# Nine identity products in two waits of the opening, and context units of group one ahead of the turned keys, in an eight-core decoder block

## The chip, the cores and the metric

The kernel runs as one program on all eight cores of one Trainium2 chip. Two cores share one batch of four: each computes what both need, and writes the 128 tokens of its own tile. Nothing is exchanged between cores. The metric is the device time in microseconds (us) of the slowest core. Engines are named as the profile names them: PE is TensorE, ACT ScalarE, DVE VectorE, POOL GpSimd, SP SyncE. A difference within 0.2% (0.8 us here) is about what a measurement of this kernel cannot tell from no change.

## The reference

Three sublayers, each followed by a layer norm of the residual sum. `_div_clamp_fp8` clips, rounds to bfloat16 and then to fp8.

```python
x = _layernorm(x + attn(x))     # gated slot attention, 16 heads, two scans over 256 tokens
x = _layernorm(x + xattn(x, ctx_2048))
x = _layernorm(x + ffn(x))      # Hadamard rotation, int8 activations, ternary weights

# xattn: 8 groups of 2 heads, head size 128
ln_out = _ln(x, ln_w, ln_b)
q  = _ln(fp8_linear(ln_out, wq));   k = _ln(fp8_linear(ln_out, wk));   v = fp8_linear(ln_out, wv)
core = softmax(q @ k.T) @ v                       # over 256 tokens
qx = _ln(fp8_linear(ln_out, wqx))
kx, vx = split(ctx_2048 @ w_kv_x.T);  kx = _ln(kx)    # over 1601 context rows
xout = softmax(qx @ kx.T) @ vx
return fp8(concat(core, xout) / smooth) @ wproj.T * scale
```

## The kernel before

`program` runs three parts one after the other: `attention_abc`, `attention_two` and `feed_forward`. The change touches `attention_two` alone. Each engine has its instructions in an order written out by hand, and semaphores hold an engine until another has delivered. All engines are in order, so a wait holds all that stands behind it.

`attention_two` has an **opening**, then a loop over the eight groups `g` (0 to 7), then a **tail** on PE after the loop. Work of group `f` (= `g + 1`) is prepared while group `g` is attended to. Group 0 and most of group 1 are prepared in the opening. fp32 products are split in a high and a low part: `three` issues three products (L139 to L141) and `exact` two (L146, L147). The steps are these, with their code names:

- A **context unit** `x_projected(f, m)`, m = 0 to 3: keys and values of 512 context rows (the last unit is 65 rows) for group f, 24 products (6 for the last). ACT empties it in `x_drained` (L1017 square, L1018 copy to `kx_raw`, L1019 copy to `vx`); DVE sums the squares (`x_stats`), POOL takes roots (`x_roots`), DVE scales the keys (`x_normed`, L1229, in two halves).
- **Turned keys** `x_turned(f, i)`, i = 0, 1 (L1529): the scaled keys transposed through the identity; ACT copies the high part (L1074), DVE subtracts the low part (`x_split`, L1235).
- **Own and key inputs** `inputs(f)`: queries of the own tile from `xq_own`, then keys and values from `xq_all`. In group 0 the first half waits for the fp8 rounding of `xq_own`, the second for that of `xq_all`, both on DVE (L686 to L698). DVE norms them (`first_inputs`, `first_inputs_normed`), PE turns them (`qk_turned`, L1520), and ACT and DVE copy and split the result (`qk_split`).
- **First values** `first_values`: the values of group 0 with the second rounding of `xq_all`. **Self scores** `self_scores`, `self_exp`, `self_normed`, `self_turned`: attention over own tokens.
- The weights of a group are split by `high_group` on ACT (L738) and `low_group` on POOL (L744), the part "ctx" (context keys and values, 128x512) and the part "own" (128x1536).
- In the loop: `scores(g, n, i)` (head n, half i), `row_max` on DVE (L1294, joined in L1298), `cross_exp` on ACT (L1086), `probs_turned(g, m)` on PE (L1581, unit m), `probs_copied` on ACT (L1101), `cross_values(g, m)` on PE (L1600). The sums of a row reach PE as `rsum_diag` (L1313) in `sums_spread` (L1590, L1591), and ACT copies them in `sums_copied` (L1129); the first `cross_values` waits for this copy.

PSUM results live in five slots (0 to 2 of two banks, 3 and 4 of one). The list `order` says which use follows which in a slot, and PE waits until the previous use is emptied. An identity product is a matmul of the identity with itself whose result nobody reads:

```python
def fill_array(pe, ident, out, n):
    for _ in range(n):
        pe.matmul(out, ident[:], ident[:], start=True, stop=True)
```

## Time and profile before

| what | us |
|---|---|
| median of three runs (range) | 411.18 (411.01 to 411.76) |
| the profiled execution, its time | 410.69 |
| its span, on its slowest core (core 6) | 408.9 |
| spans of the eight cores | 407.2, 408.7, 408.0, 408.3, 408.6, 407.6, 408.9, 407.2 |
| PE busy on core 6 | 370.2 (91% of the span) |
| DVE / ACT / POOL busy on core 6 | 273.6 / 250.6 / 225.8 |

The span runs from the first to the last instruction of a core; the time of the execution is 1.8 us more. All times in the text are from the start of core 6's span. `attention_two` begins at about 124 us on it and ends at about 383 us; the opening is over at about 160 us.

### The profile page before, as it was taken

Reading aid. Unit: us, or ns where it says so; the run is one execution under the profiler, and the core shown is the slowest. Engines: PE = TensorE matmul, PEld = TensorE weight load, DVE = VectorE, ACT = ScalarE, POOL = GpSimd, SP = SyncE. Lnnn points to the kernel's source line nnn. Section 1 sums busy time; section 2 is a strip of 40 time slices with the busy share of each in tenths; the row PEclk is TensorE's granted clock in tenths of the full one; section 3 lists DMA queues with packets and bytes.
Section 4 is the critical chain, followed back from the end, with each engine's and each line's share of the span. In section 5 each row is a group of like instructions: output and inputs, shape, how many; then the busy total and the mean of one; then the engine's idle time right before and its main releaser. Section 6 shows DMA issues by size and latency. Waiting matters only on the chain. (4 is left out here: it accounts for less than half of the span.)

```text
span 408.9 us, 6924 instructions; the slowest of 8 cores (407.2 to 408.9 us)
## 1 busy us (share of the span) xinstructions
PE 370.2 (91%) x2594; PEld 344.7 (84%) x2594; DVE 273.6 (67%) x603; ACT 250.6 (61%) x449; POOL 225.8 (55%) x214
## 2 busy tenths in 40 slices
PE   1998899999787788899999999999999999988794
PEld 1988788898687677799999999999999999978773
DVE  2175776879667788848668669669669566553554
ACT  3436346373323754887797797787978988574032
POOL 2434848667514376566666666666576566632130
PEclk9999999999899899999999999999999999998998
DMA  7840271611002204004205107001321310010000
GB/s 211 253 156 0 95 283 41 209 50 53 0 2 77 95 0 192 15 2 142 117 1 204 56 0 238 22 0 54 134 79 47 128 38 16 2 51 2 0 2 13
DMA packets 7520, 31.47 MB, mean 77 GB/s; under 512 B 2112, under 2 KB 2368, under 8 KB 5184
## 3 DMA queue, kind: packets, MB, share of 16 engines
q1 hardware_dynamic: 7488, 31.04, 22.2%
q8 instruction: 21, 0.34, 0.3%
q14 instruction: 11, 0.09, 0.1%
HBM read 30.90 MB, written 0.13 MB: 76 GB/s over the span
## 5 line engine op out<-in xcount | busy, mean ns | idle before, releaser
L139 PE MATMUL b_slot<-wb_hi,ctx_features_hi 128*128 128x256 f32 (+1 forms) x208 | 62.1, 298 | 2.1 <-ACT v_self L1041 1.1
L140 PE MATMUL b_slot<-wb_lo,ctx_features_hi 128*128 128x256 f32 (+1 forms) x208 | 58.6, 282 | 0.0
L141 PE MATMUL b_slot<-wb_hi,ctx_features_lo 128*128 128x256 f32 (+1 forms) x208 | 58.2, 280 | 0.0
L1600 PE MATMUL b_slot<-pT,vx 128*128 128x256 f32 (+1 forms) x208 | 50.4, 381 | 0.2 <-ACT pT L1101 0.2
L744 POOL TENSOR_TENSOR wb_lo<-wb_raw,wb_hi 128x512 fp32r<-128x512 f32 (+1 forms) x16 | 39.4, 2464 | 17.2 <-DVE q_lo L1282 7.6
L1600 PEld LDWEIGHTS b_slot<-pT,vx 128*128 128x128 f32 (+1 forms) x208 | 38.5, 192 | 4.3 <-ACT pT L1101 0.5
L1294 DVE TENSOR_REDUCE mxp<-b_slot 128x1 f32<-128x800 f32 (+1 forms) x32 | 31.0, 987 | 15.9 <-PE b_slot L141 15.8
L139 PEld LDWEIGHTS b_slot<-wb_hi,ctx_features_hi 128*128 128x128 f32 (+1 forms) x208 | 38.5, 185 | 2.8 <-ACT v_self L1041 1.2
L1086 ACT ACTIVATE probs_cross<-b_slot,mxx 128x800 f32<-128x800 f32 (+1 forms) x32 | 29.4, 925 | 17.5 <-DVE mxx L1298 17.1
L140 PEld LDWEIGHTS b_slot<-wb_lo,ctx_features_hi 128*128 128x128 f32 (+1 forms) x208 | 38.3, 184 | 0.6
L141 PEld LDWEIGHTS b_slot<-wb_hi,ctx_features_lo 128*128 128x128 f32 (+1 forms) x208 | 38.5, 185 | 0.0
L1017 ACT ACTIVATE kx_sq<-b_slot 128x512 f32<-128x512 f32 (+1 forms) x32 | 16.5, 516 | 33.7 <-PE b_slot L141 33.7
L936 POOL TENSOR_TENSOR rx<-ssq,neg_half 128x8 f32<-128x8 f32 (+1 forms) x16 | 22.6, 1412 | 25.8 <-DVE ssq L1215 25.3
L1101 ACT ACTIVATE pT<-b_slot 128x1024 f32<-128x1024 f32 (+1 forms) x32 | 26.9, 865 | 5.5 <-PE b_slot L1581 5.5
L1581 PE MATMUL b_slot<-ident,probs_cross 128*128 128x128 f32 (+1 forms) x208 | 27.6, 279 | 1.6 <-ACT probs_cross L1086 1.6
L139 PE MATMUL b_slot<-kx_hi,q_hi 128*128 128x400 f32 x64 | 26.1, 408 | 0.8 <-ACT probs_cross L1086 0.8
L1581 PEld LDWEIGHTS b_slot<-ident,probs_cross 128*128 128x128 f32 (+1 forms) x208 | 24.4, 144 | 2.9 <-issue 1.9
L717 POOL TENSOR_SCALAR wb_raw<-wb_raw,head_scale 128x256 f32<-128x256 f32 x48 | 22.9, 497 | 3.4 <-DVE head_scale L501 3.4
L1229 DVE TENSOR_TENSOR kx_raw<-kx_raw,rx 128x1024 f32<-128x1024 f32 (+2 forms) x24 | 17.1, 740 | 11.1 <-POOL rx L936 11.1
L280 POOL TENSOR_TENSOR w_vg_lo<-vg_raw,w_vg_hi 128x2048 fp32r<-128x2048 f32 x4 | 18.2, 4542 | 11.1 <-ACT w_vg_hi L332 11.1
L1235 DVE TENSOR_TENSOR kx_lo<-b_slot,kx_hi 128x1024 fp32r<-128x1024 f32 (+1 forms) x16 | 15.8, 990 | 12.7 <-ACT kx_hi L1074 12.7
L1221 DVE TENSOR_REDUCE ssq<-kx_sq 128x4 f32<-128x512 f32 (+1 forms) x32 | 18.4, 577 | 7.6 <-ACT kx_sq L1017 7.6
(325 smaller groups left out, 1152.7 us busy)
## 6 DMA issues: line engine op xcount, KB each, us to landing
wb_raw<-dram_w_group SPq DMA_DIRECT2D x8, 1024.0 KB, 9.4
vg_raw<-dram_abc_vg SPq DMA_DIRECT2D x4, 1024.0 KB, 7.6
wp_raw<-dram_w_proj SPq DMA_DIRECT2D x8, 512.0 KB, 4.5
sqk_raw<-dram_abc_sqk SPq DMA_DIRECT2D x3, 768.0 KB, 5.8
wo_raw<-dram_abc_wo SPq DMA_DIRECT2D x4, 512.0 KB, 4.8
ff_raw<-dram_w_gate SPq DMA_DIRECT2D x2, 1024.0 KB, 6.9
ff_raw<-dram_w_up SPq DMA_DIRECT2D x2, 1024.0 KB, 7.1
ff_raw<-dram_w_down SPq DMA_DIRECT2D x2, 1024.0 KB, 6.8
```

Source lines behind the costliest of these rows:

```text
L139: pe.matmul(out, lh, rh, start=first, stop=False, **kw)
L140: pe.matmul(out, lh, rl, start=False, stop=False, **kw)
L141: return pe.matmul(out, ll, rh, start=False, stop=last, **kw)
L717: last = pool.tensor_scalar(heads, heads, wb["head_scale"][:, kd, j:j + 1], 1.0, ALU.mult, ALU.mult)
L744: pool.tensor_tensor(wb["w"][1][:, :, heads], wb["raw"][g % 2][:, :, heads], wb["w"][0][:, :, heads].bitcast(F32), ALU.subtract).then_inc( ...
L936: pool.tensor_tensor(rx[:, t0:t1], ssq[:, t0:t1], neg_half[:, 0:t1 - t0], ALU.pow).then_inc(s["x_rms"], 1)
L1086: sl.release(act.activation(probs_x[:, n, k0:k1], score_view(g, n, i), ACT.Exp, bias=mxx[:, n:n + 1], accum_out=smp[:, n, i:i + 1]), "C", ...
L1101: sl.release(act.activation(pT[m % 2][0:r, 0:n].rearrange("p t n -> p (t n)"), flat(at("T", g, m))[0:r, 0:n * 2 * P], ACT.Copy), "T", g, m)
L1221: dve.tensor_reduce(ssq[0:r, t0:t0 + n], kx_sq[m % 2][0:r, 0:n], AX.X, ALU.add).then_inc(s["x_summed"], 1)
L1294: dve.tensor_reduce(mxp[:, n, i:i + 1], score_view(g, n, i), AX.X, ALU.max).then_inc(s["max_part"], 1)
L1581: last = pe.transpose(ps[0:r, (i * HPG + n) * P:(i * HPG + n + 1) * P], probs_x[:, n, t * P:t * P + r], ident[:])
L1600: last = pe.matmul(at("OX", g)[:, 0, 0:2 * P], vx[g % 2][0:r, t], pT[m % 2][0:r, i], start=t == 0, stop=t == CT - 1)
```

## The change

It does four things, all in `attention_two`.

1. Five calls of the identity product stand ahead of the wait for `xq_own` in `inputs(0)`, four ahead of the wait for `xq_all`.
2. In the opening, `x_projected(1, 0)` moves ahead of `x_turned(0, 0)`, and `x_projected(1, 1)` ahead of `x_turned(0, 1)`. For that ACT makes the "ctx" high part before it drains units 2 and 3 of group 0, POOL splits it once the rounding is done, DVE takes the statistics of the inputs before it scales the keys, and ACT drains unit (1, 0) before it copies the turned keys. POOL's "own" low part comes ahead of `first_value_weights`.
3. `first_values` moves from the opening into group 0, behind `scores(0, 0, 1)`, with its ACT copy; `x_normed(1, 0)` moves into group 0 on DVE. In group 0 PE turns the first probabilities before it spreads the sums, and does `cross_values(0, 0)` before it turns the second unit; ACT copies the first unit before the sums.
4. In the tail PE turns the second unit of group 7 before it spreads the sums.

```diff
@@ -809,5 +809,5 @@
         small = lambda *use: order.append((use, 4))
-        for use in (("X", 0, 0), ("X", 0, 1), ("HT",), ("X", 0, 2), ("P", 0), ("XT", 0, 0), ("X", 1, 0), ("QK", 0), ("XT", 0, 1), ("X", 1, 1), ("X", 1, 2)):
+        for use in (("X", 0, 0), ("X", 0, 1), ("HT",), ("X", 0, 2), ("P", 0), ("X", 1, 0), ("XT", 0, 0), ("QK", 0), ("X", 1, 1), ("XT", 0, 1), ("X", 1, 2)):
             big(*use)
-        small("X", 0, 3), small("SS", 0), small("V", 0), small("X", 1, 3)
+        small("X", 0, 3), small("SS", 0), small("X", 1, 3), small("V", 0)
         for g in range(GROUPS):
@@ -967,2 +967,3 @@
             x_roots(0, 0)
+            pool.wait_ge(s["rounded"], 10)
             low_group(pool, wb, 1, "ctx")
@@ -970,7 +971,6 @@
             x_roots(0, 1)
-            first_value_weights()
-            pool.wait_ge(s["x_normed"], 2)
             low_group(pool, wb, 1, "own")
-            self_normed(0)
+            first_value_weights()
             x_roots(1, 0)
+            self_normed(0)
             x_roots(1, 1)
@@ -1133,15 +1133,16 @@
             inputs_rounded()
+            sl.wait_full(act, "X", 0, 3)
+            high_group(act, wb, 1, "ctx")
             x_drained(0, 2)
             x_drained(0, 3)
-            high_group(act, wb, 1, "ctx")
             sl.wait_full(act, "P", 0)
             high_group(act, wb, 1, "own")
-            x_turned(0, 0)
+            sl.wait_full(act, "XT", 0, 0)
             x_drained(1, 0)
+            x_turned(0, 0)
             qk_turned(0)
             x_turned(0, 1)
-            self_exp(0)
             x_drained(1, 1)
+            self_exp(0)
             x_drained(1, 2)
-            first_values_copied()
             x_drained(1, 3)
@@ -1161,2 +1162,4 @@
                     self_exp(g)
+                else:
+                    first_values_copied()
                 cross_exp(g, 0)
@@ -1178,4 +1181,7 @@
                     break
-                sums_copied(g)
+                if g:
+                    sums_copied(g)
                 probs_copied(g, 0)
+                if g == 0:
+                    sums_copied(g)
                 output_weights(g)
@@ -1242,2 +1248,3 @@
                     dve.bn_stats(qk_stats[:, n], heads[n])
+                x_stats(0, 2)
                 sl.wait_full(dve, "P", 0)
@@ -1382,6 +1389,5 @@
             round_fp8_finish(dve, y_all[:, 0], e_all[:, 0], wide_all[:, 0], xq_all[:, 0], s["rounded"], 5)
-            x_normed(0, 0)
             first_heads = first_inputs()
-            x_stats(0, 2)
             x_stats(0, 3)
+            x_normed(0, 0)
             first_inputs_normed(first_heads)
@@ -1390,12 +1396,11 @@
             x_stats(1, 0)
-            self_max(0)
-            x_split(0, 1)
             qk_split(0)
-            self_sum(0)
+            x_split(0, 1)
+            x_stats(1, 1)
+            self_max(0)
             round_fp8_halfway(dve, y_all[:, 1], e_all[:, 1], s["rounded_v"], 0)
             round_fp8_finish(dve, y_all[:, 1], e_all[:, 1], wide_all[:, 1], xq_all[:, 1], s["rounded_v"], 0)
-            x_stats(1, 1)
+            self_sum(0)
             own_tokens(1, x_res, picked, x_own[:, 0])
             x_stats(1, 2)
-            x_normed(1, 0)
             x_stats(1, 3)
@@ -1412,2 +1417,3 @@
                 if g == 0:
+                    x_normed(1, 0)
                     x_normed(1, 1)
@@ -1481,2 +1487,3 @@
                 if f == 0:
+                    fill_array(pe, ident, ps[:, 0, 0:P], 5)
                     pe.wait_ge(s["rounded"], 5)
@@ -1487,2 +1494,3 @@
                     m.then_inc(s["first_qk"], 1)
+                    fill_array(pe, ident, ps[:, 1, 0:P], 4)
                     pe.wait_ge(s["rounded"], 10)
@@ -1622,10 +1630,9 @@
             inputs(0)
-            x_turned(0, 0)
             x_projected(1, 0)
+            x_turned(0, 0)
             qk_turned(0)
+            x_projected(1, 1)
             x_turned(0, 1)
             self_scores(0)
-            x_projected(1, 1)
             x_projected(1, 2)
-            first_values()
             x_projected(1, 3)
@@ -1641,2 +1648,4 @@
                 scores(g, 0, 1)
+                if g == 0:
+                    first_values()
                 if g:
@@ -1660,4 +1669,8 @@
                     projected(g - 1)
-                sums_spread(g)
+                if g:
+                    sums_spread(g)
                 probs_turned(g, 0)
+                if g == 0:
+                    sums_spread(g)
+                    cross_values(g, 0)
                 if project:
@@ -1671,3 +1684,4 @@
                     x_projected(f, 2)
-                cross_values(g, 0)
+                if g:
+                    cross_values(g, 0)
                 if project:
@@ -1684,4 +1698,4 @@
             probs_turned(GROUPS - 1, 0)
-            sums_spread(GROUPS - 1)
             probs_turned(GROUPS - 1, 1)
+            sums_spread(GROUPS - 1)
             cross_values(GROUPS - 1, 0)
```

On ACT, in the opening, these instructions stand in a row before, from the high part "ctx" (128x2x256) to the exponentials of the self scores:

```order
L738 ACTIVATE wb_hi<-wb_raw 128x2x256
L738 ACTIVATE wb_hi<-wb_raw 128x2x768
L1074 ACTIVATE kx_hi<-b_slot 128x1024
L1017 ACTIVATE kx_sq<-b_slot 128x512
L1018 ACTIVATE kx_raw<-b_slot 128x512
L1019 ACTIVATE vx<-b_slot 128x512
L1067 ACTIVATE q_full<-b_slot,ln_params 128x256
L1068 ACTIVATE qk_self<-b_slot,ln_params 128x256
L1069 ACTIVATE qk_self<-b_slot 128x256
L1074 ACTIVATE kx_hi<-b_slot 128x577
L1079 ACTIVATE probs_self,sms<-b_slot,mxs 128x256 x2
```

and these of the change, from the high part "own" (128x2x768) on:

```order
L738 ACTIVATE wb_hi<-wb_raw 128x2x768
L1017 ACTIVATE kx_sq<-b_slot 128x512
L1018 ACTIVATE kx_raw<-b_slot 128x512
L1019 ACTIVATE vx<-b_slot 128x512
L1074 ACTIVATE kx_hi<-b_slot 128x1024
L1067 ACTIVATE q_full<-b_slot,ln_params 128x256
L1068 ACTIVATE qk_self<-b_slot,ln_params 128x256
L1069 ACTIVATE qk_self<-b_slot 128x256
L1074 ACTIVATE kx_hi<-b_slot 128x577
L1017 ACTIVATE kx_sq<-b_slot 128x512
L1018 ACTIVATE kx_raw<-b_slot 128x512
```

The high part "own" (128x2x768) is now followed by the three instructions that drain context unit (1, 0), and only then by the copy of the turned keys, `kx_hi` 128x1024; the drain of unit (1, 1) now stands ahead of the self exponentials.

On PE in group 0, from the spread sums to the second `cross_values`, this stands before:

```order
L1590 MATMUL b_slot<-rsum_diag,ones_r 128x256
L1591 MATMUL b_slot<-rsum_diag,ones_r 128x256
L1581 MATMUL b_slot<-ident,probs_cross 128x128 x16
L1600 MATMUL b_slot<-pT,vx 128x256 x4
L1520 MATMUL b_slot<-ident,qk_raw 128x128 x6
L1600 MATMUL b_slot<-pT,vx 128x256 x4
L1581 MATMUL b_slot<-ident,probs_cross 128x128 x8
```

and this of the change (its lines are numbered 8 higher):

```order
L1589 MATMUL b_slot<-ident,probs_cross 128x128 x8
L1598 MATMUL b_slot<-rsum_diag,ones_r 128x256
L1599 MATMUL b_slot<-rsum_diag,ones_r 128x256
L1608 MATMUL b_slot<-pT,vx 128x256 x4
L1589 MATMUL b_slot<-ident,probs_cross 128x128 x8
L1528 MATMUL b_slot<-ident,qk_raw 128x128 x6
L1608 MATMUL b_slot<-pT,vx 128x256 x4
```

The 16 turns of the probabilities are now 8, the sums, the four calls of `cross_values(0, 0)` (eight instructions in the profile), and 8 more.

On PE in the tail, from `self_values(7)` on, this stands before (L1565 is `self_values`):

```order
L1565 MATMUL b_slot<-sT,v_self 128x256 x2
L1581 MATMUL b_slot<-ident,probs_cross 128x128 x8
L1590 MATMUL b_slot<-rsum_diag,ones_r 128x256
L1591 MATMUL b_slot<-rsum_diag,ones_r 128x256
L1581 MATMUL b_slot<-ident,probs_cross 128x128 x8
L1600 MATMUL b_slot<-pT,vx 128x256 x4
L1581 MATMUL b_slot<-ident,probs_cross 128x128 x8
```

and this of the change:

```order
L1573 MATMUL b_slot<-sT,v_self 128x256 x2
L1589 MATMUL b_slot<-ident,probs_cross 128x128 x16
L1598 MATMUL b_slot<-rsum_diag,ones_r 128x256
L1599 MATMUL b_slot<-rsum_diag,ones_r 128x256
L1608 MATMUL b_slot<-pT,vx 128x256 x4
L1589 MATMUL b_slot<-ident,probs_cross 128x128 x8
```

The second eight turns have moved ahead of the two products that spread the sums.

## Rows read from the trace of the kernel before

**Rows 1.** Windows of core 6, opening, loop and tail: busy by engine, PEclk the granted clock

```profile
core 6: us, PE busy (x) PEld busy (x) DVE busy (x) ACT busy (x) POOL busy (x), PEclk, DMA share, GB/s
136.00:140.00 4.00, 1.19 (x8) 1.01 (x8) 3.66 (x8) 4.00 (x11) 0.00 (x0) 1.00 0.00 0
140.00:142.00 2.00, 1.95 (x9) 1.96 (x10) 1.93 (x5) 0.00 (x0) 1.92 (x1) 0.54 0.01 4
173.19:366.00 192.81, 192.01 (x1346) 182.18 (x1346) 133.95 (x335) 152.49 (x287) 123.41 (x125) 1.00 0.19 68
366.00:370.00 4.00, 1.79 (x11) 1.61 (x12) 2.20 (x10) 2.95 (x7) 0.00 (x0) 0.86 0.30 117
370.00:374.00 4.00, 4.00 (x21) 3.68 (x20) 1.27 (x5) 1.41 (x2) 1.34 (x2) 0.72 0.01 4
```

**Rows 2.** The same view of core 3, one stretch of the tail

```profile
366.00:370.00 4.00, 1.14 (x9) 0.86 (x8) 2.27 (x10) 3.36 (x7) 0.00 (x0) 1.00 0.42 131
```

**Rows 3.** Timeline, TensorE in the opening: start, length, engine, line, idle and releaser

```profile
137.57 0.36 PE L146 MATMUL b_slot<-wb_hi,xq_own 128*128 128x256 f32 x1 [1.61 <-DVE xq_own L698]
140.05 0.50 PE L146 MATMUL b_slot<-wb_hi,xq_all 128*128 128x256 f32 x1 [1.29 <-DVE xq_all L698]
147.26 0.85 PE L1520 MATMUL b_slot<-ident,qk_raw 128*128 128x128 f32 x6 [0.69 <-DVE qk_raw L1259]
```

**Rows 4.** Timeline, TensorE: six calls of the identity product in the tail

```profile
380.04 1.50 PE L153 MATMUL b_slot<-ident 128*128 128x128 f32 x12
```

**Rows 5.** Timeline, GpSimd and VectorE: the low part and a neighbour

```profile
140.08 2.20 POOL L744 TENSOR_TENSOR wb_lo<-wb_raw,wb_hi 128x512 fp32r<-128x512 f32 x1 [4.72 <-ACT wb_hi L738]
...
205.16 1.30 POOL L744 TENSOR_TENSOR wb_lo<-wb_raw,wb_hi 128x512 fp32r<-128x512 f32 x1
...
139.91 1.22 DVE L1229 TENSOR_TENSOR kx_raw<-kx_raw,rx 128x1024 f32<-128x1024 f32 x1
```

**Rows 6.** Timeline, ScalarE in the opening

```profile
143.77 1.03 ACT L1074 ACTIVATE kx_hi<-b_slot 128x1024 fp32r<-128x1024 f32 x1 [0.20 <-PE b_slot L1529]
146.60 0.60 ACT L1017 ACTIVATE kx_sq<-b_slot 128x512 f32<-128x512 f32 x1 [1.81 <-PE b_slot L141]
```

**Rows 7.** Two windows and one timeline row: VectorE up to the second joined maximum

```profile
147.03:149.63 2.60, 1.30 (x10) 1.12 (x11) 2.60 (x5) 2.41 (x6) 1.26 (x3) 1.00 0.00 0
150.82:166.41 15.59, 13.69 (x102) 13.27 (x101) 13.71 (x26) 7.46 (x19) 9.21 (x12) 1.00 0.35 136
...
152.10 0.70 DVE L1280 CAST q_hi<-q_full 128x256 fp32r<-128x256 f32 x1
```

**Rows 8.** Timeline, ScalarE then TensorE in group 0

```profile
166.44 0.93 ACT L1086 ACTIVATE probs_cross<-b_slot,mxx 128x800 f32<-128x800 f32 x1 [1.27 <-DVE mxx L1298]
...
171.45 0.44 ACT L1129 ACTIVATE rsum_rows<-b_slot 128x256 f32<-128x256 f32 x1
172.11 1.02 ACT L1101 ACTIVATE pT<-b_slot 128x1024 f32<-128x1024 f32 x1 [0.23 <-PE b_slot L1581]
...
173.98 1.01 ACT L1101 ACTIVATE pT<-b_slot 128x1024 f32<-128x1024 f32 x1
...
171.04 1.93 PE L1581 MATMUL b_slot<-ident,probs_cross 128*128 128x128 f32 x16
173.19 1.99 PE L1600 MATMUL b_slot<-pT,vx 128*128 128x256 f32 x8 [0.22 <-ACT pT L1101]
...
175.68 1.89 PE L1600 MATMUL b_slot<-pT,vx 128*128 128x256 f32 x8
```

**Rows 9.** Timeline, TensorE in the tail

```profile
366.75 1.06 PE L1581 MATMUL b_slot<-ident,probs_cross 128*128 128x128 f32 x8 [1.55 <-ACT probs_cross L1086]
369.28 0.55 PE L1590 MATMUL b_slot<-rsum_diag,ones_r 128*128 128x256 f32 x1 [1.46 <-DVE rsum_diag L1313]
...
369.85 1.91 PE L1581 MATMUL b_slot<-ident,probs_cross 128*128 128x128 f32 x8
...
373.63 1.04 PE L1581 MATMUL b_slot<-ident,probs_cross 128*128 128x128 f32 x8
```

More of the change, by code:

```diff
@@ L970, in _ @@
             x_roots(0, 1)
+            low_group(pool, wb, 1, "own")
             first_value_weights()
-            pool.wait_ge(s["x_normed"], 2)
-            low_group(pool, wb, 1, "own")
+            x_roots(1, 0)
             self_normed(0)
-            x_roots(1, 0)
             x_roots(1, 1)
@@ L1133, in _ @@
             inputs_rounded()
+            sl.wait_full(act, "X", 0, 3)
+            high_group(act, wb, 1, "ctx")
             x_drained(0, 2)
             x_drained(0, 3)
-            high_group(act, wb, 1, "ctx")
             sl.wait_full(act, "P", 0)
             high_group(act, wb, 1, "own")
+            sl.wait_full(act, "XT", 0, 0)
+            x_drained(1, 0)
             x_turned(0, 0)
-            x_drained(1, 0)
             qk_turned(0)
             x_turned(0, 1)
+            x_drained(1, 1)
             self_exp(0)
-            x_drained(1, 1)
             x_drained(1, 2)
-            first_values_copied()
             x_drained(1, 3)
@@ L1382, in _ @@
             round_fp8_finish(dve, y_all[:, 0], e_all[:, 0], wide_all[:, 0], xq_all[:, 0], s["rounded"], 5)
+            first_heads = first_inputs()
+            x_stats(0, 3)
             x_normed(0, 0)
-            first_heads = first_inputs()
-            x_stats(0, 2)
-            x_stats(0, 3)
             first_inputs_normed(first_heads)
@@ L1390, in _ @@
             x_stats(1, 0)
+            qk_split(0)
+            x_split(0, 1)
+            x_stats(1, 1)
             self_max(0)
-            x_split(0, 1)
-            qk_split(0)
-            self_sum(0)
             round_fp8_halfway(dve, y_all[:, 1], e_all[:, 1], s["rounded_v"], 0)
             round_fp8_finish(dve, y_all[:, 1], e_all[:, 1], wide_all[:, 1], xq_all[:, 1], s["rounded_v"], 0)
-            x_stats(1, 1)
+            self_sum(0)
             own_tokens(1, x_res, picked, x_own[:, 0])
             x_stats(1, 2)
-            x_normed(1, 0)
             x_stats(1, 3)
@@ L1622, in _ @@
             inputs(0)
+            x_projected(1, 0)
             x_turned(0, 0)
-            x_projected(1, 0)
             qk_turned(0)
+            x_projected(1, 1)
             x_turned(0, 1)
             self_scores(0)
-            x_projected(1, 1)
             x_projected(1, 2)
-            first_values()
             x_projected(1, 3)
@@ L1684, in _ @@
             probs_turned(GROUPS - 1, 0)
+            probs_turned(GROUPS - 1, 1)
             sums_spread(GROUPS - 1)
-            probs_turned(GROUPS - 1, 1)
             cross_values(GROUPS - 1, 0)
```

## The prediction

> **What bounds the kernel now.** First comes the view by windows. From 173 us to 366 us PE is busy 192.0 of 192.8 us, so there only PE's own work counts, and whatever starts the loop earlier should end it earlier. Ahead of it and behind it PE waits: it works 1.19 of the four us from 136, and 1.79 of the four from 366. After both stretches the clock row reads low (0.54 over 140 to 142, 0.72 over 370 to 374): TensorE has fallen from 2.4 to 1.2 GHz for part of the window, having worked little before [rows 1]. Next I read the timeline of PE in the opening for what ended its waits: the rounded own tokens (1.61 us), all tokens (1.29), the normed inputs (0.69) [rows 3]. Then I read the timelines of the engines that PE waits for: POOL's low part, ACT's copies, DVE's row of short steps [rows 5 to 8]. Last comes the tail, where PE waits 1.55 us for the last exponentials and 1.46 for the spread sums [rows 9].
>
> **The identity products.** Six calls took 1.50 us, 0.25 each [rows 4]. Five are 1.25 us in a wait of 1.61, four are 1.0 in one of 1.29 [rows 3], so both fit, and cost nothing as long as the rounding on DVE is as late as now, which the change leaves as it is. PE's work from 136 to 140 becomes 1.19 + 2.25 = 3.4 of 4 us. I take it that the clock then stays at 2.4 GHz: the half speed came after 1.19 busy of 4 [rows 1]. The eight products from 140.05 then take the 1.19 us of the first eight, and the inputs are full at 141.2 (142.0 now, at half speed).
>
> **The new order of the opening.** Unit (1, 0) now needs the low part "ctx". It starts at 140.05 behind the rounding, as now (140.08). Now it takes 2.20, beside DVE's scaling of the keys (1.22 us from 139.91); elsewhere the same instruction takes 1.30 [rows 5]. In the change DVE reads PSUM for its statistics there, so I take 1.30, with 2.20 as the other bound: done at 141.35, and PE starts the unit at 141.5. 24 products at 0.12 end it at 144.35; the keys' eight turns take 1.06 (as in [rows 9]), to 145.4.
>
> The Trainium skill, in "SBUF — State Buffer" under its rule on the shared port pair, says that a VectorE operation with two SBUF inputs and a GpSimd operation that reads SBUF exclude each other: the later one waits for the whole of the earlier. By that rule the low part would cost up to the 1.22 us of its neighbour more than 1.30, 2.5 in all; the row shows 2.20, and I go by the row.
>
> ACT must now drain unit (1, 0) first, 0.60 for each of three instructions that overlap a little, 1.5 in all, and then copy the turned keys, 1.03 [rows 6]: the high keys are there at 147.95, where now they are at 144.8. This is what the move costs. DVE splits them, scales the second half and sums unit (1, 0): this took 2.6 us on a DVE busy throughout, 147.03 to 149.63 [rows 7], and ends at 150.6. PE meanwhile turns the inputs (released about 146.4, 0.7 earlier than now, since their statistics come first), does unit (1, 1) from 147.3 and unit (1, 2) from 151.4 and no longer decides.
>
> **DVE carries the rest of the opening.** From 150.82 to 166.41 it does all that stands between the sums of unit (1, 0) and the joined maximum of head 1. The change keeps this set and only reorders it. The window is 15.6 us, with 13.7 busy [rows 7] and three waits of 1.4 in all, so 14.2 of steps with their gaps. Part of it is stretched by POOL's "own" low part and scaling: the cast of the queries took 0.70 against 0.29 in group 1, and the second rounding and two row maxima together 0.5 more than their equals. With the low part moved ahead of it I take 13.2, and add 0.6 for two new waits (for the second high keys, and for `scores(0, 1, 0)` behind `first_values`). The maximum is then ready at 150.6 + 13.8 = 164.4, and the exponentials of head 1 start there, 2.0 us earlier than now (166.44) [rows 8].
>
> **Group 0 gives part of it back.** Now ACT goes from these exponentials to the copy of the sums in 5.0 us, with 0.1 of idle time, and to the two copies of the probabilities [rows 8]. In the change the first of these comes at 164.45 + 4.9 = 169.35, the sums follow, 1.02 + 0.44 less an overlap of 0.1, to 170.7. `cross_values(0, 0)` starts at 170.85 (now 173.19). But only behind it are the second eight probabilities turned: 170.85 + 1.83 (173.19 to 175.02 now) + 1.06 = 173.7; ACT copies for 1.01, and `cross_values(0, 1)` starts at 174.9 against 175.68 [rows 8]. So 2.0 becomes **0.8 us**, and PE waits about 1.7 us ahead of the first values and 0.6 ahead of the second, where now it waits 1.38 and 0.2. From here PE is continuous, and 0.8 reaches the tail. The moved `first_values` costs PE nothing new: its eight products only change place.
>
> **The tail.** The first eight turns start as now at 366.75; the second eight follow, to 368.7, in what was the wait for the sums. The sums are spread at 369.28 as now, relative to the exponentials. PE's work between the waits of 1.55 and 1.46 doubles, 2.0 instead of 1.06. If the clock then stays up, the sums take 0.4 instead of 0.8, ACT's copy 0.44, and `cross_values(7, 0)` runs from 370.3 for 1.83, to 372.1 instead of 373.63 [rows 8, 9]: **1.5 us**. If the clock still falls, the copy ends at 370.5 and the values at 372.7: 0.95 us. The eight turns at half speed took 1.91 against 1.06 [rows 9], which is where the difference lies. What follows (the projections, the last values, their rounding) hangs on PE and moves with it.
>
> Sum on the profiled execution: 410.7 - 0.8 - 1.5 = 408.4. That execution stands 0.5 below the median of the runs shown, so the median becomes 411.2 - 2.3 = **408.9 us**. The slowest of eight cores decides. Core 3 shows no low clock in its tail (1.00 with 1.14 busy of 4 [rows 2]) and so can gain little there, but its span is 0.6 us shorter already.
>
> **Rivals.**
>
> *The clock falls in a new gap* (0.25). In group 0 PE now waits 0.5, works 1.4, waits 1.7, and waits once more. That is more idle time in a row than now, when the clock stays up there, and less than ahead of the two falls of [rows 1]. A fall during the first values and the eight turns costs 0.85 for the turns by [rows 9] and some 0.3 for the values: the opening's 0.8 becomes -0.3, and 409.9 to 410.0 results. If it is the tail's fall that stays, 409.4.
> The Trainium skill speaks for this one: "TensorE: Matmul & The Clock Gate", under the second failure mode, says that short idle gaps between groups of matmuls can make the clock swing between its two rates. By it this case would be the likeliest, with the time just given; here the trace shows both, waits with and without a fall.
>
> *The low part or DVE is late* (0.13). With 2.20 for the low part, unit (1, 0) and all behind it come 0.9 later and the opening gains nothing: 411.2 + 0.1 - 1.5 = 409.8. DVE's 13.8 is as uncertain.
>
> *Nothing to be seen* (0.12). The clock falls at 140 in spite of the products: unit (1, 0) ends 1.0 later, the opening loses 0.2, and the tail gives between 0.95 and 0.2 on the core that decides: 410.5 to 411.2.
>
> *Slower* (0.08). Placing `cross_values(0, 0)` ahead of the second turns puts a turn and a copy in series behind it: by the working above it costs 2.0 - 0.8 = 1.2 us, and it loses as soon as the exponentials of head 1 start less than 1.2 earlier than now. If they start no earlier at all, as ACT's late high keys (147.95 for 144.8) could make it on a DVE with no slack, the opening is 1.2 slower; against a tail that gives 0.2 on a core like 3 that is 412.2.
>
> **How the numbers follow.** My forecast, 2.3 us faster, gets 0.42; with the tail's smaller gain beside it, the range runs from 408.0 (0.9 lower: DVE without its two new waits, 0.6, and a shorter wait behind ACT) to 410.6, which leaves out most of the last rival and half of the one before. Faster by more than 0.8 us: the forecast, the clock rival and the late part, 0.42 + 0.25 + 0.13 = 0.80. Within: 0.12. Slower: 0.08.
>
> **What would show each step.** The clock row over 140 to 144 should read 1.00; the low part 1.30; PE's unit (1, 0) start at about 141.5; the high keys 128x1024 end near 148; the exponentials of head 1 start near 164.4; `cross_values(0, 1)` near 174.9, and the clock over 168 to 175 at 1.00; in the tail 16 turns in a row, and `cross_values(7, 0)` within 1.1 us of the start of the sums. I am wrong if DVE's reordered row has waits that I did not see, or if the clock goes low in group 0.

## The result: 1.4 us faster

| | kernel before | kernel of the change |
|---|---|---|
| median | 411.1 us | 410.1 us |
| range of the runs | 410.2 to 411.8 | 409.7 to 410.4 |
| ratio (95% interval) | 1 | 0.9965 (0.995 to 0.9981) |
| profiled execution: time, span | 410.7, 408.9 (core 6) | 409.7, 408.0 (core 0) |
| longest and shortest span of a core | 408.9, 407.2 | 408.0, 404.3 |
| clock, mean of a core's span | 0.982 to 0.985 | 0.989 to 0.998 |

The medians differ by 1.0 us; the ratio, by which the kernels are compared below, is worth 1.4 us (0.6 to 2.1). A second measurement gave 0.9965 (0.9952 to 0.9978) once more. The forecast was 2.3 us, 408.9. The time that came is that of the first rival, a fall of the clock in a new gap (409.9 to 410.0). Medians and ratios here and below leave out the executions in which the cores of one die all ran much longer at a lower clock.

Cores begin their first matmul at different moments, between 6.8 and 8.9 us in this profile. Core 0 of after (8.42) and core 6 of before (8.46) began nearly together, so their times can be set side by side. Core 5 of after (8.85) is shown as well, because its clock did not fall in group 0.

### The profile page after: what moved, and what is told of

It is laid out like the page before. It is cut to its first block and busy times, and to the rows that moved or that the text cites. A ratio compares the mean times of both kernels' runs of the same rounds, so it can differ in the third digit from the quotient of the medians.

```text
span 408.0 us, 6961 instructions; the slowest of 8 cores (404.3 to 408.0 us)
## 1 busy us (share of the span) xinstructions
PE 372.1 (91%) x2612; PEld 345.4 (85%) x2612; DVE 272.4 (67%) x603; ACT 250.1 (61%) x449; POOL 226.3 (55%) x214
## 5 line engine op out<-in xcount | busy, mean ns | idle before, releaser
L744 POOL TENSOR_TENSOR wb_lo<-wb_raw,wb_hi 128x512 fp32r<-128x512 f32 (+1 forms) x16 | 38.5, 2406 | 19.0 <-DVE q_lo L1289 7.6
L139 PEld LDWEIGHTS b_slot<-wb_hi,ctx_features_hi 128*128 128x128 f32 (+1 forms) x208 | 38.3, 184 | 2.5 <-issue 1.7
L140 PEld LDWEIGHTS b_slot<-wb_lo,ctx_features_hi 128*128 128x128 f32 (+1 forms) x208 | 38.3, 184 | 0.7
L717 POOL TENSOR_SCALAR wb_raw<-wb_raw,head_scale 128x256 f32<-128x256 f32 x48 | 24.0, 521 | 3.4 <-DVE head_scale L501 3.4
```

The costliest lines, as they stand in the source:

```text
L139: pe.matmul(out, lh, rh, start=first, stop=False, **kw)
L140: pe.matmul(out, lh, rl, start=False, stop=False, **kw)
L717: last = pool.tensor_scalar(heads, heads, wb["head_scale"][:, kd, j:j + 1], 1.0, ALU.mult, ALU.mult)
L744: pool.tensor_tensor(wb["w"][1][:, :, heads], wb["raw"][g % 2][:, :, heads], wb["w"][0][:, :, heads].bitcast(F32), ALU.subtract).then_inc( ...
```

## The profile after

First the windows of core 0 (times, busy us with counts by engine, the granted clock, the DMA share and GB/s), to be read against [rows 1]:

```profile
core 0: us, PE busy (x) PEld busy (x) DVE busy (x) ACT busy (x) POOL busy (x), PEclk, DMA share, GB/s
136.00:140.00 4.00, 3.47 (x29) 3.09 (x27) 3.66 (x9) 3.88 (x11) 0.05 (x1) 1.00 0.00 0
140.00:142.00 2.00, 1.74 (x13) 1.56 (x14) 1.97 (x12) 0.83 (x1) 1.25 (x1) 1.00 0.00 0
...
170.50:174.00 3.50, 3.42 (x12) 2.86 (x13) 2.08 (x6) 0.89 (x1) 1.98 (x3) 0.65 0.02 5
366.00:370.00 4.00, 2.05 (x17) 1.82 (x17) 2.23 (x11) 3.36 (x7) 0.00 (x0) 1.00 0.37 131
370.00:374.00 4.00, 3.43 (x21) 3.00 (x22) 1.85 (x7) 1.46 (x3) 1.34 (x2) 1.00 0.02 4
```

The three rows that read low before now read 1.00: at 140 (0.54 before), at 366 (0.86) and at 370 (0.72). A new low row stands at 170.5, in group 0. The same stretch on core 5, where the clock stayed at its upper level:

```profile
170.20:174.00 3.80, 3.49 (x22) 3.03 (x22) 2.08 (x6) 1.73 (x2) 1.98 (x3) 1.00 0.02 4
```

Over all eight cores the falls from 2.4 to 1.2 GHz are these (a core can have one at each place; one in the last microseconds of the span, which every core of every run has, is left out):

| profile | near 110 (the branch of attention ahead of this stage) | near 140 | near 150 | group 0 | tail |
|---|---|---|---|---|---|
| before | 8 cores | 8 | 1 (core 3) | 0 | 7 (on cores 2 and 5 twice as long as on the others) |
| after | 4 | 0 | 0 | 6 | 0 |
| after, measured again | 5 | 0 | 0 | 5 | 0 |

So the new fall is no property of one core. The other place, near 110, lies ahead of every instruction that the change moves.

The timeline of TensorE, core 0, in the opening (start, length, idle time and its releaser in brackets), against [rows 3]:

```profile
136.01 1.27 PE L153 MATMUL b_slot<-ident 128*128 128x128 f32 x10
137.35 0.39 PE L146 MATMUL b_slot<-wb_hi,xq_own 128*128 128x256 f32 x1
...
138.41 1.06 PE L153 MATMUL b_slot<-ident 128*128 128x128 f32 x8
139.92 0.39 PE L146 MATMUL b_slot<-wb_hi,xq_all 128*128 128x256 f32 x1 [0.46 <-DVE xq_all L698]
...
141.40 0.36 PE L139 MATMUL b_slot<-wb_hi,ctx_features_hi 128*128 128x256 f32 x1 [0.26 <-POOL wb_lo L744]
```

The nine products (eighteen recorded instructions) lie inside the two waits, which shrink from 1.61 and 1.29 to nothing and 0.46. Both releases by VectorE come within 0.25 us of when they came before. The context unit (1, 0), moved to this place, runs from 141.40, as soon as the low part is there. The low part itself, and ScalarE's steps up to the copies in group 0, against [rows 5, 6, 8]:

```profile
139.95 1.30 POOL L744 TENSOR_TENSOR wb_lo<-wb_raw,wb_hi 128x512 fp32r<-128x512 f32 x1 [4.91 <-DVE xq_all L698]
...
146.83 1.05 ACT L1074 ACTIVATE kx_hi<-b_slot 128x1024 fp32r<-128x1024 f32 x1
...
164.31 0.93 ACT L1086 ACTIVATE probs_cross<-b_slot,mxx 128x800 f32<-128x800 f32 x1 [1.89 <-DVE mxx L1305]
...
169.08 1.08 ACT L1101 ACTIVATE pT<-b_slot 128x1024 f32<-128x1024 f32 x1
169.99 0.46 ACT L1129 ACTIVATE rsum_rows<-b_slot 128x256 f32<-128x256 f32 x1
...
175.14 1.02 ACT L1101 ACTIVATE pT<-b_slot 128x1024 f32<-128x1024 f32 x1 [3.75 <-PE b_slot L1589]
```

The exponentials of head 1 begin at 164.31 (before 166.44), 2.1 us earlier: the rewritten opening did bring its work forward. Now TensorE in group 0, core 0 and then core 5, against [rows 8]:

```profile
167.33 1.09 PE L1589 MATMUL b_slot<-ident,probs_cross 128*128 128x128 f32 x8 [0.32 <-ACT v_self L1054]
...
170.59 2.83 PE L1608 MATMUL b_slot<-pT,vx 128*128 128x256 f32 x8 [1.92 <-ACT rsum_rows L1129]
173.21 1.89 PE L1589 MATMUL b_slot<-ident,probs_cross 128*128 128x128 f32 x8
...
176.21 1.99 PE L1608 MATMUL b_slot<-pT,vx 128*128 128x256 f32 x8 [0.46 <-ACT pT L1101]
178.04 0.71 PE L1589 MATMUL b_slot<-ident,probs_cross 128*128 128x128 f32 x5
```

```profile
139.65 0.39 PE L146 MATMUL b_slot<-wb_hi,xq_all 128*128 128x256 f32 x1 [0.46 <-DVE xq_all L698]
...
170.30 1.96 PE L1608 MATMUL b_slot<-pT,vx 128*128 128x256 f32 x8 [1.92 <-ACT rsum_rows L1129]
172.10 1.04 PE L1589 MATMUL b_slot<-ident,probs_cross 128*128 128x128 f32 x8
...
174.25 1.99 PE L1608 MATMUL b_slot<-pT,vx 128*128 128x256 f32 x8 [0.46 <-ACT pT L1101]
176.08 1.25 PE L1589 MATMUL b_slot<-ident,probs_cross 128*128 128x128 f32 x10
```

Both cores wait the same 1.92 us ahead of `cross_values(0, 0)`. Behind it core 0 needs 2.83 and 1.89 where core 5 needs 1.96 and 1.04. That is the new fall: 0.85 for the turns, and 0.8 for the values ahead of them (173.21 - 170.59 = 2.62 from start to start against 1.80).

Last the tail, core 0, against [rows 9]:

```profile
367.40 1.98 PE L1589 MATMUL b_slot<-ident,probs_cross 128*128 128x128 f32 x16 [1.55 <-ACT probs_cross L1086]
369.93 0.36 PE L1598 MATMUL b_slot<-rsum_diag,ones_r 128*128 128x256 f32 x1 [0.55 <-DVE rsum_diag L1320]
...
370.97 1.97 PE L1608 MATMUL b_slot<-pT,vx 128*128 128x256 f32 x8 [0.57 <-ACT rsum_rows L1129]
372.77 1.04 PE L1589 MATMUL b_slot<-ident,probs_cross 128*128 128x128 f32 x8
```

From the first turn to the turns of unit 2 it takes 372.77 - 367.40 = 5.37 us, where it took 373.63 - 366.75 = 6.88 before: 1.51 us. It is 5.36 to 5.38 on all eight cores. What this gain is made of shows on core 3 of the kernel before, the one core whose clock did not fall in the tail:

```profile
367.62 1.06 PE L1581 MATMUL b_slot<-ident,probs_cross 128*128 128x128 f32 x8 [1.55 <-ACT probs_cross L1086]
...
373.07 1.04 PE L1581 MATMUL b_slot<-ident,probs_cross 128*128 128x128 f32 x8
```

It took 5.45 us in the old order. The other seven took 6.88 to 7.11, and 8.20 where the fall was twice as long. So at a full clock the new order gains 0.08 us; nearly all of the 1.5 is the fall that no longer comes.

**A measure of the opening.** Below I use the stretch from the first product with `xq_all` to the turns of unit 2 in group 0. It is 177.41 - 140.05 = 37.36 us before (core 6), 178.04 - 139.92 = 38.12 after on core 0, and 176.08 - 139.65 = 36.43 after on core 5. The start of the last row of before is this one:

```profile
177.41 0.82 PE L1581 MATMUL b_slot<-ident,probs_cross 128*128 128x128 f32 x6
```

So with the clock up the opening gains 0.93 us, and with the fall it loses 0.76. On core 0 the sum is -0.76 + 1.51 = 0.75 us gained, and its span less its start is 399.6 against 400.4 before on core 6, 0.8 less.

## The experiments

Theory A: the forecast's steps hold, but the 1.9 us wait that the moved `cross_values(0, 0)` opens makes the clock fall, for 1.3 to 1.7 us. Rival B: the opening is worth little in itself, whatever the clock does, because work was only put in another order. Rival C: the order of `cross_values` and the second turns costs time by ScalarE's copies alone. Rival C and Theory A can both hold. Ratios are to the kernel before, which ran on the same chip. "Span less start" is the mean over the eight cores of the profiled execution: before 400.3, after 398.2 (again 398.3).

### The gap filled, the order kept

```
                     sums_spread(g)
+                    sl.wait_free(pe, "T", g, 3)
+                    fill_array(pe, ident, at("T", g, 3)[:, 0, 0:P], 5)
                     cross_values(g, 0)
```

> The changed kernel with five more calls of the identity product in group 0, between the spread of the sums and cross_values(0, 0), into the slot of the last turned unit; nothing else. Theory A (the clock that falls on six of eight cores at about 170 us costs the opening its gain): five calls at 0.25 us fill 1.25 of the 1.9 us gap, the clock row stays at 1.00 there on all or nearly all cores, cross_values(0, 0) still starts near 170.7 and cross_values(0, 1) near 174.9 instead of 176.2, and the median is 0.8 to 1.3 us below that of the changed kernel (ratio to the kernel before about 0.993 to 0.995). Rival B (the slowest core is set by when its first data arrive, not by the clock): ratio unchanged at 0.9965.

Measured: 408.7 us, ratio **0.9929** (0.9916 to 0.9942), span less start 397.8. That is 1.5 us below the change by the ratios, a little more than expected. No core fell in group 0, though five of them had fallen near 110, and every core of the change that did so fell in group 0 too. TensorE of core 6, from its first turns:

```profile
168.14 1.09 PE L1589 MATMUL b_slot<-ident,probs_cross 128*128 128x128 f32 x8 [0.32 <-ACT v_self L1054]
...
170.11 1.38 PE L153 MATMUL b_slot<-ident 128*128 128x128 f32 x10 [0.64 <-ACT y_self L1094]
171.39 1.97 PE L1608 MATMUL b_slot<-pT,vx 128*128 128x256 f32 x8
```

`cross_values(0, 0)` starts 3.25 us after the first turns (3.26 in the kernel of the change), so five more identity products cost nothing and keep the clock up. Every core's stretch is 36.4 to 36.6 us, as on core 5 of after. The part of Theory A that names the clock is shown.

### Unit 1 turned first

```
                 if g == 0:
                     sums_spread(g)
-                    cross_values(g, 0)
...
                 probs_turned(g, 1)
...
-                if g:
-                    cross_values(g, 0)
+                cross_values(g, 0)
```

> The changed kernel with the second eight turns of group 0 put back ahead of cross_values(0, 0), so that they run in the gap while PE waits for the copied sums. Theory A: the gap shrinks from 1.9 to under 1.2 us and holds work, the clock stays up; the turn and copy that stood in series behind the first values leave the chain, so cross_values(0, 1) starts at about 173.2 instead of 174.9 (clock up) or 176.2 (clock low): 1.7 to 3 us below the changed kernel, ratio about 0.989 to 0.992. Rival (the loop has another limit that takes over, ACT or POOL in group 1, or the high weights of group 2): less than 0.8 us below the changed kernel.

Measured: 406.7 us, ratio **0.9881** (0.9866 to 0.9896), span less start 396.1, the fastest kernel of the study: 3.5 us below the change by the ratios, more than the 1.7 to 3 expected. Core 4:

```profile
139.97 0.39 PE L146 MATMUL b_slot<-wb_hi,xq_all 128*128 128x256 f32 x1 [0.47 <-DVE xq_all L698]
...
167.38 1.09 PE L1589 MATMUL b_slot<-ident,probs_cross 128*128 128x128 f32 x8 [0.32 <-ACT v_self L1054]
...
169.55 1.09 PE L1589 MATMUL b_slot<-ident,probs_cross 128*128 128x128 f32 x8 [0.84 <-DVE kx_lo L1241]
170.62 1.97 PE L1608 MATMUL b_slot<-pT,vx 128*128 128x256 f32 x8
...
173.08 1.89 PE L1608 MATMUL b_slot<-pT,vx 128*128 128x256 f32 x8
174.81 1.25 PE L1589 MATMUL b_slot<-ident,probs_cross 128*128 128x128 f32 x10
```

`cross_values(0, 0)` starts 3.24 us after the first turns, no later than in the change, and the second turns stand in what was the wait. The second values start at 173.08 with no wait. The stretch is 34.84 us, 1.59 less than on core 5 of after, at the same clock. So besides the fall the placement costs 1.6 us, which is Rival C. The change paid both.

### The nine products taken out

```
-                    fill_array(pe, ident, ps[:, 0, 0:P], 5)
...
-                    fill_array(pe, ident, ps[:, 1, 0:P], 4)
```

> The changed kernel without its nine identity products. Theory A (they hold the clock at 140 us, worth about 1.0 us on unit (1, 0) and the turned keys): the clock row falls to about 0.5 over 140 to 143 on most cores, the exponentials of head 1 start at about 165.3 instead of 164.3, and the median is 0.7 to 1.3 us above the changed kernel, near the kernel before. Rival (the products are idle decoration and the clock would have stayed up in the new order): no difference to the changed kernel.

Measured: 410.3 us, ratio **0.9975** (0.996 to 0.999), span less start 399.3. The clock fell near 140 on five cores and in group 0 on three; core 5 had both, and its first fall was twice as long as the others. Core 3 had neither. Against the change the median is 0.4 us higher by the ratios, less than expected: a core that falls near 140 is mostly spared in group 0, and of the three that kept their clock near 140 two fell in group 0. In this order the products partly decide where the clock falls, not whether. On core 1, which fell near 140 and not in group 0, the stretch is 37.37 us, 0.94 above core 5 of after; the three others of this kind took 37.4 to 38.0.

### The tail put back

```
             probs_turned(GROUPS - 1, 0)
-            probs_turned(GROUPS - 1, 1)
             sums_spread(GROUPS - 1)
+            probs_turned(GROUPS - 1, 1)
```

> The changed kernel with the old tail: the sums of group 7 are spread between the two sets of eight turns. Theory A (the tail gives 1.5 us, of which about 0.6 through the clock): 1.2 to 1.6 us above the changed kernel, ratio 0.9995 to 1.001, and the clock row over 366 to 374 low again on most cores. Rival (most of the gain is the opening's): under 0.5 us above the changed kernel.

Measured: 413.2 us, ratio **1.0046** (1.0029 to 1.0063), span less start 399.4. On core 4 the stretch of the tail is 6.88 us again, to the hundredth what it was before:

```profile
367.01 1.06 PE L1589 MATMUL b_slot<-ident,probs_cross 128*128 128x128 f32 x8 [1.55 <-ACT probs_cross L1086]
...
370.10 1.91 PE L1589 MATMUL b_slot<-ident,probs_cross 128*128 128x128 f32 x8
...
373.89 0.82 PE L1589 MATMUL b_slot<-ident,probs_cross 128*128 128x128 f32 x6
```

The median is 3.3 us above that of the change by the ratios, twice what was expected. In the profiled execution the span less start of the two cores with a fall in group 0 and in the tail is 401.1 and 400.9, and 397.6 of core 6, which had neither. The slowest of eight collects both. The clock fell in the tail on five cores. Four of them took 6.79 to 6.88 us for its stretch and core 3 took 8.21, while the three without a fall took 5.44 and 5.45, only 0.08 above the change. So putting the order back costs time by the fall that it lets in. That explains the direction; the profiled execution was the fastest (411.2), so the full size is not shown by it. Without its tail, the change makes the kernel slower.

### Only the tail, only the products, and both, on the kernel before

The new order of the tail alone:

> The kernel before with only the new order of the tail (sixteen turns in a row, then sums_spread). Theory A, that the tail's second gap let the clock fall on most cores: the stretch from the first turn to the last unit's turns goes from 6.88 us to about 5.4, the clock stays up behind it, and the kernel is 1.5 us faster where its slowest core had one fall there, up to 3 where it had more: ratio 0.993 to 0.997. Rival, that the order alone counts and the clock falls as before: 0.5 us, ratio 0.999.

Measured: 410.2 us, ratio **0.9971** (0.9959 to 0.9982), span less start 398.9. There was no fall in the tail on any core, and its stretch took 5.36 or 5.37 us on all eight. That is 1.2 us by the ratio, just short of Theory A's lower end.

The nine products alone:

> The kernel before with only the nine identity products, nothing moved. Theory A: the clock stays up near 140 us on all cores, where all eight fell before, and the unit of inputs is over some 0.8 to 1 us earlier; if the later stages follow, ratio 0.997 to 0.998. Rival, that the fall only moves to the next gap of the opening, as it did between the kernel of the change and the one without products: within 0.4 us of the kernel before, ratio 0.999 to 1.001.

Measured: 411.5 us, ratio **1.0003** (0.9991 to 1.0015), span less start 400.3: nothing. The clock did stay up near 140 on all eight cores. Why it was worth nothing stands in the timeline of core 2:

```profile
138.97 0.39 PE L146 MATMUL b_slot<-wb_hi,xq_all 128*128 128x256 f32 x1 [0.47 <-DVE xq_all L698]
...
145.92 0.85 PE L1522 MATMUL b_slot<-ident,qk_raw 128*128 128x128 f32 x6 [1.50 <-DVE qk_raw L1259]
147.85 0.69 PE L1531 MATMUL b_slot<-ident,kx_raw 128*128 128x128 f32 x5 [1.08 <-DVE kx_raw L1229]
```

The turns of the queries wait for VectorE in any case. They start 6.95 us after the first product with `xq_all` instead of 7.21 [rows 3], and the wait ahead of them is 1.50 instead of 0.69: most of what the fall cost, the wait had hidden. On cores 0, 4 and 7 of the kernel before they start at 6.95 in spite of the fall. On three cores the clock fell some ten us later instead, in the unit behind these two waits; core 1:

```profile
149.00:152.50 3.50, 3.50 (x16) 3.14 (x15) 1.00 (x2) 0.93 (x2) 2.94 (x1) 0.58 0.00 0
```

There it was not hidden: the stretch is 38.74 us on core 1 and 37.09 on core 2.

Both together:

> The kernel before with the new tail and the nine products, no unit of the opening moved. If the moves of the opening are worth nothing once the clock has fallen in group 0 (Theory A: from 0.5 us lost to 0.2 gained), this kernel is as fast as the kernel of the change or up to 1 us faster: ratio 0.993 to 0.9965. Rival, that the moved order brings its own gain: 0.5 to 1 us above the kernel of the change, ratio 0.9975 to 0.999.

Measured: 409.2 us, ratio **0.9948** (0.9928 to 0.9969), span less start 398.2. The kernel of the change, with all its moved units, is no faster than this one (0.9965). The only falls left are those near 110, on all eight cores. Core 0's stretch is 37.11:

```profile
139.18 0.38 PE L146 MATMUL b_slot<-wb_hi,xq_all 128*128 128x256 f32 x1 [0.47 <-DVE xq_all L698]
...
176.29 0.38 PE L1583 MATMUL b_slot<-ident,probs_cross 128*128 128x128 f32 x2
```

### Unit 1 turned first, without the products

> The order with unit 1 turned ahead of the values of group 0 (the fastest so far, 0.9881), but without the nine identity products. Theory A, that each fall of the clock costs 1 to 1.5 us and that here no later gap is left for it to move to: the clock falls near 140 us on most cores and the kernel is 0.8 to 1.5 us above the one with products, ratio 0.9905 to 0.992. Rival, that the fall near 140 is hidden by waits behind it: within 0.4 us, ratio 0.988 to 0.989.

Measured: 408.3 us, ratio **0.9922** (0.9905 to 0.994), span less start 396.9. The clock fell near 140 on five cores and nowhere later in the opening. Core 1, one of them, took 36.27 us for the stretch, 1.43 more than core 4 did with the products; the five took 35.8 to 36.8, the last with a fall twice as long. Core 4 here, without a fall, took 34.85.

The same nine products that are worth nothing in the old order are worth 1.7 us here by the ratios, or 1.2 if the second measurement of the kernel with them (0.9893, below) is taken.

### One move alone, on the tail and the products

```
                 probs_turned(g, 0)
+                if g == 0:
+                    cross_values(g, 0)
...
-                cross_values(g, 0)
+                if g:
+                    cross_values(g, 0)
```

> The kernel before with the new tail and the nine products (0.9948), and of the opening's moves only one: cross_values of unit (0,0) ahead of the turn of unit 1. Theory, that this move alone opens the gap in which the clock falls: a PE wait of some 1.8 to 2 us for ScalarE ahead of cross_values(0,0), a fall there on more than half of the cores, and 0.8 to 2 us above the kernel without the move, ratio 0.9965 to 0.9995. Rival, that the loss needs the other moves of the opening too (ScalarE being late by them): at most 0.4 us above, ratio 0.994 to 0.996.

Measured: 411.8 us, ratio **0.9998** (0.998 to 1.0016), span less start 400.3, 2.1 us worse than without the move by the ratios. The size is the upper end of what was foretold; the mechanism is not the one foretold: in this order no core fell in group 0. TensorE and then ScalarE of core 5:

```profile
168.78 1.03 PE L1583 MATMUL b_slot<-ident,probs_cross 128*128 128x128 f32 x8
170.93 1.99 PE L1602 MATMUL b_slot<-pT,vx 128*128 128x256 f32 x8 [1.11 <-ACT pT L1101]
...
174.91 1.99 PE L1602 MATMUL b_slot<-pT,vx 128*128 128x256 f32 x8 [0.46 <-ACT pT L1101]
176.74 0.49 PE L1583 MATMUL b_slot<-ident,probs_cross 128*128 128x128 f32 x3
```

```profile
170.78 1.05 ACT L1108 ACTIVATE wp_hi<-wp_raw 128x1024 fp32r<-128x1024 f32 x1
173.84 1.02 ACT L1101 ACTIVATE pT<-b_slot 128x1024 f32<-128x1024 f32 x1 [2.01 <-PE b_slot L1583]
```

Its stretch begins at 138.05 and is 38.69 us, 1.58 more than the 37.11 without the move. TensorE waits for the first copy, ScalarE then waits 2.01 us for the turns queued behind the values, and TensorE waits again for the second copy. Rival C is shown on a second order, with the same price. Two cores (0 and 1) fell near 150 besides.

### The change and the best version once more, beside this one

> The kernel of the change once more, so that it stands on the same chip as the two others. Theory, that its moves of the opening gain nothing as a whole: within 0.5 us of the kernel before with tail and products alone, ratio 0.994 to 0.997. Rival, that the first measurement was too low or too high by chance: outside of that. A fall of the clock in group 0 on most cores is expected, none near 140 us and none in the tail.

> The kernel of the change with unit 1 turned ahead of cross_values(0,0), once more beside the other two. Theory: 3 to 3.5 us below the kernel of the change, ratio 0.987 to 0.990. Rival, that its first time was of a lucky chip: ratio above 0.991.

Measured: **0.9965** (0.9952 to 0.9978) and **0.9893** (0.9877 to 0.991), 409.9 and 407.0 us, both as expected. The best version is 3 us below the change and 4.4 below the kernel before.

### The ledger

The stretch of the opening in us, by order and by where the clock fell, over the cores of the profiled executions (cores with two falls in it, or one twice as long, are left out):

| order | no fall | near 140 | near 150 | in group 0 |
|---|---|---|---|---|
| before's | 37.1 | 37.2 to 37.4 | 38.7 | |
| before's, values first | 38.7 | | 40.3 | |
| the change's | 36.4 to 36.6 | 37.4 to 38.0 | | 37.9 to 38.3 |
| the change's, unit 1 turned first | 34.8 to 35.0 | 35.8 to 36.3 | | |

The moved context units, with the steps reordered around them, are worth 37.1 - 34.8 = 2.3 us. The early values take 1.6 of it back, in either order. A fall takes 0.1 to 1.9, by where it comes and in which order. Rival B falls: the reordered opening, without the early values, is worth more than anything else in the change.

## Why the prediction was right in sign and range, and where it missed

**The products.** Right: they lie in the waits, and the clock row reads 1.00 at 140 on all cores. The prediction let the whole 0.8 us that the products with `xq_all` lost to the fall come back. In the old order the fall had cost 0.1 to 0.3 us, as the run of the products alone shows; it counts for more (0.9 to 1.6) only in the orders of the change.

**The low part and the unit.** Right: 1.30 us, the unit from 141.40 to 144.47 (141.5 and 144.35 foretold), the high keys to 147.88 (147.95). In [rows 5] the same step took 2.20 while VectorE scaled `kx_raw`, a step with two inputs in SBUF that had 1.05 of its 1.22 us still to go; here statistics read from the slot and a one-input reduce stand beside it. The Trainium skill, "SBUF — State Buffer", under who interferes with whom, has it that a VectorE step with two SBUF inputs contends with GpSimd's reads and one with a single SBUF input outside its 2-port modes does not. By this rule, the trace agrees, 1.30 against 2.20.

**The exponentials.** 164.31, foretold 164.4. VectorE's row behind the sums of unit (1, 0) took 13.5 us where 13.8 were added up: of the 0.6 for two new waits only one of 0.27 shows.

**Group 0.** The times hold on the cores whose clock stayed up: core 5, taken to core 6's start by the `xq_all` product (0.40 us), has `cross_values(0, 0)` at 170.70 and `cross_values(0, 1)` at 174.65, foretold 170.85 and 174.9. The opening's gain there is 0.93, foretold 0.8. **The step that failed is the clock over 168 to 175**, foretold 1.00. It fell there on six of eight cores (0.65 from 170.5 to 174 on core 0). It turned 0.9 gained into 0.8 lost, where the rival's own price had been 1.1 in all (0.85 for the turns, 0.3 for the values). The values term was too small: 0.8 in place of 0.3.

**The tail.** Foretold 1.5 us from the first turn on, measured 1.51, and the clock stayed up on all cores. The split was not measured as foretold: the prediction gave 0.95 to the order and 0.55 to the clock. No run has the new order with a fall, so the 0.95 is met by none. Between core 3 before and the change, both at a full clock, the order gains 0.08, and on the core that decides the rest, 1.4, is the clock.

**The sum on the core that decides.** Cores without the new fall gained the forecast 2.3 and more (397.0 to 397.1 against a mean of 400.3, and these had no fall near 110 either). Six of eight fell, and the slowest of eight sets the time. A fall that is likely on each core is then nearly sure for the kernel; the prediction gave it 0.25, and the forecast 0.42. That the wait was longer than any in that place before, and directly behind a short burst, was written down and not followed. The Trainium skill, "TensorE: Matmul & The Clock Gate", under the second failure mode, says that a TensorE which idles briefly and often between groups of matmuls swings between its two rates. The trace agrees on core 0, with 0.65 behind a wait of 1.92; core 5 with the same wait kept 1.00.

**What was luck.** The forecast's sign rests on the tail: with the old tail the change is slower (1.0046), so the opening's forecast gain of 0.8 did not come in the kernel as built. And the rival's 409.9 to 410.0 came out with a price for the fall that was 0.6 too small. By the price measured, core 0 gains 0.75 us over core 6 before; the ratio says 1.4 (0.6 to 2.1), and what the slowest of eight adds to the 0.75 is not shown.

**The price of the series.** The slower rival had it: a turn and a copy in series behind the early values, 1.2 us. Measured alone it is 1.6. It was counted as given and not asked about: nobody needs the first values early, since `cross_values(0, 0)` waits for ScalarE's copy in any case, and the second turns fit into just that wait.

## What to carry to other kernels

When an engine must wait for a copy, put ready work of its own into that wait, above all the work that the next copy needs; a consumer moved ahead of the next producer makes two engines wait in turns. Price a fall of TensorE's clock by the slack behind it, and check whether a removed fall shows up at a later wait: in the old order it did on three of eight cores in one run and on none in another. A reordering that ends a fall is best priced on a core that had none: in the tail that left 0.08 of 1.5 us to the order. On eight cores count how many of them a risk hits: what falls on most of them falls on the slowest.

## What the runs showed of the hardware

- The place of a fall is not fixed by the program. With the same instructions and the same waits some cores fall and others do not (6 and 5 of 8 in group 0; core 5 with 1.92 us of waiting kept its clock). In the two profiles of the change, 9 core executions fell near 110, and all 9 fell in group 0 too; of the 7 that did not, 2 did. With the tail put back, which keeps this opening, it was 4 of 4 and none of 4. Why is open.
- Waits of 1.38, 1.11 and 0.46 us in group 0 (the one move alone) made no core fall there; 0.32, 1.92 and 0.46 did on most.
- The falls near 110 are dear as well: among the six cores of the change with the fall in group 0, the four with both have a span less start of 398.6 to 399.6, the two with one 397.4 and 397.9. In the best version the six cores with a fall near 110 have 396.0 to 397.1 and the two without 395.3 and 395.6. The change does not touch that place, and filling a wait there was not tried.
- Products whose result is not read cost TensorE next to nothing inside the wait of group 0: five of them took 1.38 us, and the work behind began 3.25 us after the turns in place of 3.26.
